# A transformer block kernel: Gelu's table fetched ahead, its casts as own steps, reciprocals in two transfers, all steps on one line of slots

### Which function is being tuned?

```python
shift_a, scale_a, gate_a, shift_m, scale_m, gate_m = split(silu(c) @ W_mod + b_mod, 6)
qkv = (_ln(x) * (1 + scale_a) + shift_a) @ W_qkv + b_qkv            # NH = 16 heads of 16
x = x + gate_a * (softmax(q k^T * hd**-0.5) v @ W_proj + b_proj)
q_c = _ln(x) @ W_qc + b_qc;  k_c, v_c = split(_ln(context) @ W_kvc + b_kvc, 2)
x = x + (softmax(q_c k_c^T * hd**-0.5) v_c @ W_cproj + b_cproj)
h = gelu((_ln(x) * (1 + scale_m) + shift_m) @ W_mlp1 + b_mlp1)      # 256 -> 1024, tanh form
out = x + gate_m * (h @ W_mlp2 + b_mlp2)
```

### What was edited?

ScalarE's Gelu step now begins with a one-column Gelu on a scratch tile, ahead of its waits. Its four casts (`g_hi_0` to `g_hi_3`) leave the step and get slots of their own; the wait for the previous batch's mlp2 goes with the first of them. The values' output is laid out so that the eight transfers that bring the reciprocals back become two. The slots are one running line over all batches (`moment`, `Timeline`) in place of iterations, with the predecessor in a bank or a walk looked up on that line. Nearly every step has a new slot and most products a new bank; the two walks keep their places (`AHEAD` is empty), which before were constants. The slots loop now begins two slots before iteration -1 for `load_x`. No operation on data is added or dropped but the one-column Gelu.

```diff
 
 PLAN = {
-    "load_x": (-1, 0, 0), "ln1": (-1, 0, 4), "norm1": (-1, 0, 6), "t1": (-1, 0, 8), "t1_hi": (-1, 0, 9),
-    "t1_lo": (-1, 0, 10), "q": (-1, 1, 1), "q_hi": (-1, 1, 3), "q_lo": (-1, 1, 4), "stack_q": (-1, 1, 8),
-    "k": (-1, 1, 6), "k_hi": (-1, 1, 6), "k_lo": (-1, 1, 8), "stack_k": (-1, 1, 10), "v": (0, 0, 7),
-    "v_hi": (0, 0, 8), "split_self": (0, 0, 15), "m_self": (0, 1, 0), "m_copy_self": (0, 1, 0),
-    "o_gather_self": (1, 0, 13), "o_recip_self": (1, 0, 13), "r_out_self": (1, 0, 14), "r_back_self": (1, 0, 14),
-    "o_norm_self": (1, 0, 14), "o_hi_self": (1, 1, 4), "o_lo_self": (1, 1, 7), "rows_a": (0, 1, 7),
-    "xr": (0, 1, 12), "proj": (1, 1, 9), "x2": (1, 1, 11), "x2_add": (1, 1, 11), "ln2": (1, 1, 13),
-    "norm2": (1, 1, 14), "t2": (2, 0, 1), "t2_hi": (2, 0, 1), "t2_lo": (2, 0, 2), "qc": (2, 0, 5),
-    "qc_hi": (2, 0, 5), "qc_lo": (2, 0, 6), "stack_qc": (2, 0, 8), "xc": (3, 1, 10), "load_c": (0, 0, 14),
-    "lnc": (0, 0, 15), "normc": (0, 1, 7), "tc": (1, 0, 14), "tc_hi": (1, 0, 14), "tc_lo": (1, 0, 15),
-    "kc": (1, 1, 3), "kc_hi": (1, 1, 7), "kc_lo": (1, 1, 9), "stack_kc": (2, 0, 5), "vc": (2, 0, 10),
-    "vc_hi": (2, 0, 11), "split_cross": (3, 0, 0), "m_cross": (3, 0, 0), "m_copy_cross": (3, 0, 2),
-    "o_gather_cross": (3, 1, 10), "o_recip_cross": (3, 1, 13), "r_out_cross": (3, 1, 13),
-    "r_back_cross": (4, 0, 1), "o_norm_cross": (4, 0, 1), "o_hi_cross": (4, 0, 4), "o_lo_cross": (4, 0, 4),
-    "cproj": (4, 0, 6), "x3": (4, 0, 7), "ln3": (4, 0, 9), "norm3": (4, 0, 12), "rows_b": (3, 1, 4),
-    "t3": (4, 0, 13), "t3_hi": (4, 0, 13), "t3_lo": (4, 0, 14), "xm": (4, 0, 13), "mlp1_0": (4, 1, 0),
-    "mlp1_1": (4, 1, 1), "mlp1_2": (4, 1, 1), "mlp1_3": (4, 1, 1), "gelu": (4, 1, 0), "g_lo_0": (4, 1, 6),
-    "g_lo_1": (4, 1, 6), "g_lo_2": (4, 1, 6), "g_lo_3": (4, 1, 7), "mlp2_0": (4, 1, 10), "mlp2_1": (4, 1, 12),
-    "mlp2_2": (4, 1, 14), "mlp2_3": (5, 0, 2), "y": (5, 0, 4), "y_add": (5, 0, 4), "store": (5, 1, 3),
+    "max_self": (0, 0, 0), "exp_self": (0, 1, 6), "max_cross": (2, 1, 0), "exp_cross": (3, 0, 6),
+    "load_x": (-2, 1, 14), "ln1": (-1, 0, 0), "norm1": (-1, 0, 5), "t1": (-1, 0, 9), "t1_hi": (-1, 0, 9),
+    "t1_lo": (-1, 0, 10), "q": (-1, 0, 14), "q_hi": (-1, 0, 15), "q_lo": (-1, 0, 15), "stack_q": (-1, 1, 5),
+    "k": (-1, 1, 2), "k_hi": (-1, 1, 2), "k_lo": (-1, 1, 6), "stack_k": (-1, 1, 6), "v": (-1, 1, 10),
+    "v_hi": (-1, 1, 11), "split_self": (0, 0, 15), "m_self": (0, 1, 1), "m_copy_self": (0, 1, 1),
+    "o_gather_self": (1, 0, 11), "o_recip_self": (1, 0, 12), "r_out_self": (1, 0, 12), "r_back_self": (1, 0, 14),
+    "o_norm_self": (1, 1, 1), "o_hi_self": (1, 1, 3), "o_lo_self": (1, 1, 4), "rows_a": (0, 0, 2),
+    "xr": (0, 1, 14), "proj": (1, 1, 6), "x2": (1, 1, 8), "x2_add": (1, 1, 13), "ln2": (1, 1, 13),
+    "norm2": (2, 0, 1), "t2": (2, 0, 2), "t2_hi": (2, 0, 2), "t2_lo": (2, 0, 2), "qc": (2, 0, 4),
+    "qc_hi": (2, 0, 5), "qc_lo": (2, 0, 6), "stack_qc": (2, 0, 6), "xc": (2, 0, 13), "load_c": (-1, 1, 13),
+    "lnc": (0, 1, 3), "normc": (0, 1, 4), "tc": (1, 0, 9), "tc_hi": (1, 0, 14), "tc_lo": (1, 1, 0),
+    "kc": (1, 1, 3), "kc_hi": (1, 1, 14), "kc_lo": (2, 0, 2), "stack_kc": (2, 0, 3), "vc": (2, 0, 10),
+    "vc_hi": (2, 0, 10), "split_cross": (3, 0, 0), "m_cross": (3, 0, 1), "m_copy_cross": (3, 0, 2),
+    "o_gather_cross": (3, 1, 9), "o_recip_cross": (3, 1, 13), "r_out_cross": (3, 1, 13), "r_back_cross": (4, 0, 0),
+    "o_norm_cross": (4, 0, 2), "o_hi_cross": (4, 0, 3), "o_lo_cross": (4, 0, 5), "cproj": (4, 0, 6),
+    "x3": (4, 0, 7), "ln3": (4, 0, 9), "norm3": (4, 0, 9), "rows_b": (4, 0, 9), "t3": (4, 0, 13),
+    "t3_hi": (4, 0, 13), "t3_lo": (4, 0, 14), "xm": (4, 1, 0), "mlp1_0": (4, 1, 0), "mlp1_1": (4, 1, 0),
+    "mlp1_2": (4, 1, 0), "mlp1_3": (4, 1, 0), "gelu": (4, 1, 0), "g_hi_0": (4, 1, 5), "g_hi_1": (4, 1, 7),
+    "g_hi_2": (4, 1, 7), "g_hi_3": (4, 1, 9), "g_lo_0": (4, 1, 6), "g_lo_1": (4, 1, 7), "g_lo_2": (4, 1, 10),
+    "g_lo_3": (4, 1, 11), "mlp2_0": (4, 1, 12), "mlp2_1": (4, 1, 14), "mlp2_2": (5, 0, 1), "mlp2_3": (5, 0, 3),
+    "y": (5, 0, 5), "y_add": (5, 0, 5), "store": (6, 0, 1),
 }
 
 BANK = {
-    "m_self": 2, "m_cross": 0, "qc": 2, "cproj": 0, "tc": 0, "kc": 1, "t3": 1, "mlp1_0": 1, "mlp1_1": 0,
-    "mlp1_2": 2, "mlp1_3": 1, "vc": 1, "t1": 0, "proj": 0, "mlp2": 1, "q": 0, "k": 2, "v": 1, "t2": 2,
+    "m_self": 0, "m_cross": 2, "qc": 2, "cproj": 0, "tc": 1, "kc": 0, "t3": 0, "mlp1_0": 0, "mlp1_1": 2,
+    "mlp1_2": 1, "mlp1_3": 2, "vc": 2, "t1": 0, "proj": 2, "mlp2": 1, "q": 2, "k": 1, "v": 1, "t2": 2,
 }
 
-DENSE = {n: BANK[n] for n in sorted(BANK, key=lambda n: PLAN["mlp2_0" if n == "mlp2" else n][1:])}
-MAX_LAG = {"self": 0, "cross": 2}
-EXP_LAG = {"self": 0, "cross": 3}
-EXP_START = 6
+AHEAD = {}
+
+PE_ORDER = ("m_self", "m_cross", "qc", "cproj", "tc", "kc", "t3", "mlp1_0", "mlp1_1", "mlp1_2", "mlp1_3", "vc", "t1",
+            "proj", "mlp2", "q", "k", "v", "t2")
 AV_AFTER = 6
...
+def moment(step, n):
+
+    lag, half, slot = PLAN[step]
+    return ((n + lag) * 2 + half) * TILES + slot - AHEAD.get(n, {}).get(step, 0)
+
+
+class Timeline:
+
+
+    def __init__(self, batches, kinds):
+        self.steps, self.max, self.exp, self.av = {}, {}, {}, {}
+        for n in range(batches):
+            b = Batch(n)
+            for kind in kinds:
+                for t in range(0, TILES, 2):
+                    self.max[moment(f"max_{kind}", n) + t] = (kind, b, t)
+                    self.exp[moment(f"exp_{kind}", n) + t] = (kind, b, t)
+                for g in range(4):
+                    self.av[moment(f"exp_{kind}", n) + AV_AFTER + 4 * g] = (kind, b, g)
+            for step in PLAN:
+                if step[:4] not in ("max_", "exp_"):
+                    self.steps[step, moment(step, n)] = b
...
+
+        def predecessors(turns):
+            turns = [t[1:] for t in sorted(turns)]
+            return dict(zip(turns[1:], turns))
+
+        every = [(kind, n) for kind in kinds for n in range(batches)]
+        self.max_before = predecessors((moment(f"max_{k}", n), k, n) for k, n in every)
+        self.exp_before = predecessors((moment(f"exp_{k}", n), k, n) for k, n in every)
+        self.tenant_before = {}
+        for bank in set(BANK.values()):
+            self.tenant_before.update({unit[1:]: before[1:] for unit, before in predecessors(
+                (moment("mlp2_0" if u == "mlp2" else u, n), i, u, n)
+                for i, u in enumerate(PE_ORDER) if BANK[u] == bank for n in range(batches)).items()})
+        self.first = min(at for _, at in self.steps)
+        self.last = max(max(at for _, at in self.steps), max(self.av))
...
+    line = Timeline(NB, KINDS)
+
+    def slots(at, late_setup, last_setup=None):
+
+        for slot in range(line.first, line.last + 1):
+            if slot == 0:
                 late_setup()
+            if slot == 2 * TILES and last_setup:
                 last_setup()
+            at(slot, lambda step: line.steps.get((step, slot)))
...
-        r_dram = {k: dram(f"r_dram_{k}", [2, 4, 2, 2, T]) for k in KINDS}
+        r_dram = {k: dram(f"r_dram_{k}", [2, 4, 2, C * T]) for k in KINDS}
...
-                nc.sync.dma_start(o_d[kind][:], o_sb[kind][1:P:32].rearrange("p i (a e) -> p (i a) e", e=32)
+                nc.sync.dma_start(o_d[kind][:], o_sb[kind][1:P:32].rearrange("p g (a e) -> p (g a) e", e=32)
                                   ).then_inc(o_d_in[kind][b.u], 16)
                 sp_wait(ot_lo[kind], b.n)
                 for g in range(2):
-                    nc.sync.dma_start(o_n[kind][64 * g:64 * g + 64], o_sb[kind][0:P:2, :, g * T:(g + 1) * T]
+                    nc.sync.dma_start(o_n[kind][64 * g:64 * g + 64], o_sb[kind][0:P:2, g]
                                       ).then_inc(o_n_in[kind][b.u], 16)
 
             def r_store(b, kind):
                 sp_wait(o_recip[kind], b.n + 1)
-                flat = r_dram[kind][b.u].rearrange("j i g (a e) -> (j i g a) e", e=32)
+                flat = r_dram[kind][b.u].rearrange("j g (a e) -> (j g a) e", e=32)
                 nc.sync.dma_start(flat, o_r[kind][:]).then_inc(r_out[kind][b.u], 16)
 
             def r_fetch(b, kind):
                 sp_wait(r_out[kind][b.u], dmas(b, 1))
                 sp_wait(o_mult[kind], b.n)
                 for g in range(2):
-                    for j in range(4):
-                        src = r_dram[kind][b.u, j, :, g]
-                        (i_step, i_n), (e_step, e_n) = [tuple(v) for v in src.ap]
-                        nc.sync.dma_start(o_rb[kind][64 * g + HD * j:64 * g + HD * j + HD],
-                                          bass.AP(tensor=src.tensor, offset=src.offset,
-                                                  ap=[[0, HD], [i_step, i_n], [e_step, e_n]])).then_inc(o_rb_in[kind][b.u], 16)
+                    rows = r_dram[kind][b.u, :, g]
+                    (j_step, j_n), (e_step, e_n) = [tuple(v) for v in rows.ap]
```

(201 more changed lines are left out.)

421 lines of the change are left out of this document (135 added, 286 removed).

### What did one profiled run look like?

One profiled execution on the slowest core, in us unless ns is written; L12 is line 12 of the kernel. 1 busy time (PEld: TensorE's weight loads), 2 busy tenths in 40 slices (PEclk: granted clock), 3 DMA queues, 4 the chain that ended last, 5 costly groups with the idle time before them and its releaser, 6 DMA issues.

```text
span 1631.3 us, 40543 instructions
## 1 busy us (share of the span) xinstructions
PE 1406.4 (86%) x15090; PEld 918.4 (56%) x15090; DVE 1145.2 (70%) x2477; ACT 1130.6 (69%) x2343; POOL 718.4 (44%) x1005
## 2 busy tenths in 40 slices
PE   3477899989999899999999999999999998988764
PEld 1234466666666666666665666666666566655433
DVE  4657877777887777777788777777778877765411
ACT  3144687877777777787777778777777777776541
POOL 2232345454455445445445544544544544543222
PEclk8678999999999999999999999999999999999877
DMA  5122333233233233233323333323232323321100
GB/s 157 51 74 74 94 92 90 91 89 95 81 97 92 86 89 96 87 90 90 93 86 96 89 90 90 95 90 88 90 99 81 95 85 90 86 74 59 44 28 20
DMA packets 166118, 138.08 MB, mean 85 GB/s; under 512 B 45921, under 2 KB 156674, under 8 KB 165922
## 3 DMA queue, kind: packets, MB, share of 16 engines
q1 hardware_dynamic: 165922, 135.48, 27.9%
HBM read 56.60 MB, written 9.57 MB: 41 GB/s over the span
## 4 chain that ended last, share of the span: by engine, by line
PE 33%; SPq 20%; ACT 20%; DMA 11%; DVE 8%; issue 5%; POOL 3%; POOLq 0%; ACTq 0%; DVEq 0%
SPq L436 12%; PE o_ps L678 8%; SPq L469 6%; ACT G L835 6%; PE dense_ps L351 5%; PE max_ps L643 4%; PE dense_ps L353 4%; PE dense_ps L352 4%; DMA r_dram_cross<-o_r_cross 4%; DMA o_rb_cross<-r_dram_cross 3%; ACT g_split L789 3%; DVE mx_self L1002 3%; PE exp_ps L660 3%; ACT probs L804 3%; PE dense_ps L585 3%
## 5 line engine op out<-in xcount | busy, mean ns | idle before, releaser
L804 ACT ACTIVATE probs<-exp_ps 128x512 f32<-128x512 f32 x1024 | 558.1, 602 | 247.8 <-PE exp_ps L660 244.6
L1002 DVE TENSOR_REDUCE mx_cross<-max_ps 128x2 f32<-128x512 f32 x512 | 328.4, 683 | 202.6 <-PE max_ps L643 198.4
L1002 DVE TENSOR_REDUCE mx_self<-max_ps 128x2 f32<-128x512 f32 x512 | 329.0, 684 | 62.6 <-PE max_ps L643 59.3
L1110 POOL TENSOR_TENSOR o_n_self<-o_n_self,o_rb_self 128x512 f32<-128x512 f32 x32 | 40.6, 1269 | 267.1 <-DMA o_rb_self<-r_dram_self 267.1
L1143 POOL TENSOR_TENSOR g_split<-G,g_split 128x512 f16<-128x512 f32 x128 | 144.7, 1156 | 28.2 <-ACT g_split L789 26.6
L660 PE MATMUL exp_ps<-q_stack_cross,k_stack_cross 50*128 50x256 f16 x1024 | 100.7, 274 | 63.8 <-ACT probs L804 55.4
L351 PE MATMUL dense_ps<-mlp_hi,g_split 128*128 128x256 f16 x512 | 141.9, 277 | 6.4 <-POOL g_split L1143 3.9
L678 PE MATMUL o_ps<-probs,V_cross 128*32 128x256 f32 x2048 | 141.9, 396 | 0.6 <-ACT o_sb_cross L812 0.6
L351 PE MATMUL dense_ps<-xt,mlp_hi 128*128 128x256 f16 x512 | 140.7, 275 | 1.9 <-DVE xt L964 1.9
L678 PE MATMUL o_ps<-probs,V_self 128*32 128x256 f32 x2048 | 142.2, 397 | 0.0
L352 PE MATMUL dense_ps<-mlp_lo,g_split 128*128 128x256 f16 x512 | 140.7, 275 | 0.0
(11 more groups left out here) (212 smaller groups left out, 3351.3 us busy)
## 6 DMA issues: line engine op xcount, KB each, us to landing
q_stack_self<-split_q SPq DMA_DIRECT2D x192, 64.0 KB, 2.6
k_stack_self<-split_k SPq DMA_DIRECT2D x192, 64.0 KB, 2.5
k_stack_cross<-split_kc SPq DMA_DIRECT2D x192, 64.0 KB, 2.6
q_stack_cross<-split_qc SPq DMA_DIRECT2D x192, 64.0 KB, 2.6
X<-in_x SPq DMA_DIRECT2D x32, 256.0 KB, 2.8
Ctx<-in_ctx SPq DMA_DIRECT2D x32, 256.0 KB, 3.0
rows_a<-rows_a_dram SPq DMA_DIRECT2D x32, 256.0 KB, 4.1
o_n_self<-o_sb_self SPq DMA_DIRECT2D x64, 128.0 KB, 3.0
```

The costliest lines, as they stand in the source:

```text
L804: nc.scalar.activation(probs[:, (t + ab) % 8], exp_ps[:, ab], ACT.Exp).then_inc(exp_taken[kind], 1)
L1002: nc.vector.tensor_reduce(mx[kind][:, :, ab, t // 2], max_ps[:, ab].rearrange("p (q k) -> p q k", q=2), AX_X, ALU.max).then_inc(max_taken[ ...
```

### How fast was the old version?

| | before |
|---|---|
| time, median of 3 runs | 1634.08 us (1629.98 to 1639.45) |
| profiled execution | 1633.06 us, span 1631.3 us |
| busy: TensorE matmul | 1406.4 us (86%) |
| busy: VectorE | 1145.2 us (70%) |
| busy: ScalarE | 1130.6 us (69%) |
| busy: GpSimd | 718.4 us (44%) |
| mean granted TensorE clock | 0.958 of full |
| HBM traffic over the span | 41 GB/s |

### What was expected?

TensorE was taken to bound the kernel's middle. Per batch 0.4 us of exp wait and 0.2 of ot_cross wait, 19 us in all, plus 3 in the drain: 1634 - 22 = 1612 us, 8 in 10 between 1580 and 1644.

### What happened to the run time?

New time over old: 0.9616, so faster.

The changed kernel takes 1570.6 us (median of 4 runs, 1565.23 to 1577.15) against 1632.0 us for the kernel before: ratio 0.9616, 95% interval 0.9587 to 0.9645. That is 61 us less; 22 were forecast.

What follows compares the result with a forecast made beforehand.

Steps and rivals of the forecast that it cites:

- TensorE bounds the middle, with 3.2 us of idle time a batch: In the kernel's middle: TensorE is busy 185.6 to 186.5 of every 200 us; a 44.4 us batch has 3.2 idle.
- 0.4 us of the exp wait come back by the Gelu part: ScalarE's Gelu block: table load ahead and casts moved out give back 0.4 of 1.4 us exp wait per batch.
- The casts still have to be paid later: On ScalarE: four casts, 2.5 us a batch, leave the Gelu block but still cost time, so not all is gained.
- Two transfers for eight bring the outputs 2.5 us sooner: Reciprocals' transfers: issuing falls from 3.58 to about 1 us, twice per batch; outputs reach their projections about 2.5 us sooner.
- In the drain about 3 us once: At the end of the run, a latency chain: about 3 us saved once.
- The many moved steps are taken as neutral: New slots across the kernel: no gain or loss counted, only the width of the range.
- A stall at t2 or qc, 1646 us: t2 one slot behind norm2, qc two behind t2: 0.9 us TensorE stall there or at a bank; slower 0.24.

### Why the prediction had the direction right and missed the size

The kernel got faster by 61 us (1632.0 to 1570.6 us, ratio 0.9616, interval 0.9587 to 0.9645). The prediction was 1612 us with a range of 1580 to 1644, so the direction held and the time fell outside the range.

**The main cause.** The work is the same; what TensorE waits for each batch is less. In the middle of the run its idle time fell from 3.2 to 1.5 us a batch and the pace from 44.6 to 43.1 us. Two parts make it. The new slots and banks without the Gelu part took 1606.0 us (ratio 0.9844), 25 us of the gain. The Gelu part on the new slots (the casts at late slots, the table fetched ahead) is worth the other 37 us (0.9844 to 0.9616). TensorE's waits from 400 to 1200 us of one traced execution each, in us, say what each part took away:

| kernel | time (ratio) | exp matmuls, for ScalarE | of these behind the Gelu block | maxima, for VectorE | mlp1_3, for its bank | projection, for ot_cross | idle in all |
|---|---|---|---|---|---|---|---|
| before | 1632.0 (1) | 25.6 | 25.6 | 17.2 | none | 9.4 | 57.5 |
| new slots, Gelu step as before | 1606.0 (0.984) | 28.5 | 20.6 | 4.3 | 8.8 | none | 41.8 |
| new slots, table ahead, casts at early slots | 1592.6 (0.972) | 28.0 | 20.7 | 8.6 | none | none | 38.6 |
| new slots, casts at late slots, table not ahead | 1595.3 (0.979) | 13.9 | none | 13.4 | 8.4 | none | 37.0 |
| changed kernel | 1570.6 (0.962) | 15.2 | none | 12.1 | none | none | 28.5 |

The slots took away the wait for ot_cross and most of the waits for the maxima. The late casts took away the stall of the exp matmuls behind the Gelus. The table ahead took away mlp1_3's wait for the Gelus of mlp1_1.

**"TensorE bounds the middle, with 3.2 us of idle time a batch": right,** and so was the list of what it waits for. The forecast took back only 0.6 of it, though; 1.5 to 1.7 us came back.

**"0.4 us of the exp wait come back by the Gelu part": the term that failed, by its size and in part by its way.** The step counted the table's 1.16 us and the casts' 2.5 us and then credited 0.4 us of the 3.7, 13 us in all, since the casts are paid later; the Gelu part gave 37. The stall behind the Gelus, 1.42 us a batch before, went whole. But it went by the place of the casts, not by a shorter block. The time from the last exponential ahead of the Gelus to the first behind them is 9.2 us before, 8.8 with the new slots alone, 7.9 with the casts moved as well and 7.2 with the table ahead too (means); it is also 7.2 us with the casts at the early slots, and there the stall is as large as with the Gelu step of before (20.7 and 20.6 us in 800). The table's part did come, but by another wait than the one forecast: with the one-column Gelu alone taken out the kernel took 1595.3 us (ratio 0.9792), 29 us more by the ratios (22 to 35 by their intervals), while the exp wait did not grow (13.9 us against 15.2) and mlp1_3 waited 8.4 us for its bank. The traces show less than 29: 0.5 us of idle time a batch, 15 us over 31 batches. The casts moved late, with the table still late, are 8 us (0.9844 to 0.9792), hardly more than the intervals leave open. ScalarE's average of 69% busy says nothing of such a stretch. The Trainium skill, page "ScalarE: Activation LUTs", section "What ACT_TABLE_LOAD costs", puts a table load at about 1283 ns plus a drain of about 1380 ns. The trace agrees on the 1283 ns. A drain of that length doesn't show: in the kernel before a load begins at 808.78 us and takes 1.28, and the first Gelu starts at 810.07, right behind it; the measurement decides.

**"The casts still have to be paid later": right, and their place decides.** With the casts at slots 2 to 5, in the midst of the first exponentials behind the Gelus, in place of 5 to 9, the kernel took 1592.6 us (ratio 0.9719), 17 us more by the ratios. The exp wait is 12.8 us larger in 800, and the waits for the maxima are 3.5 us smaller.

**"Two transfers for eight bring the outputs 2.5 us sooner": wrong.** With eight transfers in the changed kernel it took 1568.1 us against 1570.6 with two, the same within the intervals. The estimate took issuing time for latency. Two transfers are issued in 1.24 us and not 3.58, but from the first issue to the use of the data it takes 6.5 us for cross and 5.5 for self with two, 5.1 and 5.2 with eight (medians). Each of the eight lands 1.8 us (median) after its own issue, the early ones while the later are issued. That the wait of the projection for ot_cross disappeared was the slots' doing, as it was also gone with the new slots and no Gelu part. All 15 exp waits that are left in the changed kernel from 400 to 1200 us stand right behind ScalarE's wait for the cross output, which ends this way of the cross reciprocals.

**"In the drain about 3 us once": near in size, not shown by its cause.** The drain took 192.3 us before and 186.8 after. In one trace each, it took 180.2 us with eight transfers and 192.4 with the Gelu step as before, so the two transfers are not what shortened it.

**"The many moved steps are taken as neutral": wrong, the second large miss.** They are worth 25 us alone, by the waits for VectorE's maxima (17.2 to 4.3 us in 800) and for ot_cross (9.4 to none). They also are what makes the Gelu part pay. On the old slots, with the casts at 2 to 5 and the two transfers, it made the kernel slower: 1653.7 us, ratio 1.0135. One step of the new order stands out in a run: q's product, moved ahead of the Gelu block. In the changed kernel it stands where the kernel before stalled 0.67 us ahead of a cross maximum, leaves only a short transposition between mlp1 and the exp matmuls, and lets SyncE stack q early. With q's product, cast and low half put back alone the changed kernel took 1730.8 us (ratio 1.0573). This shows that the new plan needs it, not that it is worth 160 us: the rest of the plan is laid around it.

**"A stall at t2 or qc, 1646 us": it didn't come.** Neither has a line among TensorE's waits of the changed kernel from 700 to 1100 us. The price was a little high for its own terms: 0.9 us in 32 batches is 29 us, and with the 22 us forecast back that makes 1641.

**Left open:** which of the moved slots and banks give the 25 us, as they were only tried together; what the early gathers would give, as the run that tried them made TensorE wait for the stacking (1804.6 us); how much the table alone would give on the old slots, which was not run, and what share of the loss there is the casts' place or q's. Two runs on the old slots with late casts, with q late and early, took 1787.6 and 1802.0 us and can't answer: in GpSimd's order the late subtractions came behind other steps, mlp2 stood 3.7 us for them each batch, and TensorE came back at a granted clock of 0.50.

### What carries over to other kernels?

Find the places at which the busiest engine stands for another one, and list its waits by place for every variant, not only their sum. Here a shorter Gelu block did not shorten the stall behind it (20.6 us with a block of 8.8 us, 20.7 with one of 7.2); keeping the casts out of the first exponentials behind the block did. A table load that can run while its engine would wait anyway is cheap to move, and what it frees can be another wait than the one in view. When a step is freed, look at what comes next in the order of each in-order engine and queue, the transfer queue too: the same edit was worth 37 us in one order and lost time in another. Here fewer, larger transfers saved issuing time, not latency.

### What did the runs show of the hardware that was not expected?

Broadcasting the same 256 KB from DRAM over the partitions took, from the first issue to its use, 5.1 us (cross) and 5.2 us (self) in eight transfers and 6.5 and 5.5 us in two (medians of the batches from 400 to 1200 us, same plan and layout). Fewer transfers did not land sooner.

In these runs a stall of TensorE was paid twice. Where it stood 4.7 us for a stacking transfer, the next 5 us were busy through at a granted clock of 0.60; where it stood 3.7 us for GpSimd, it came back at 0.50, the 1.2 GHz level; and 1.75 us of waiting, in a stretch in which it was busy 0.50 of 2 us, was followed by 2 us at 0.50. The runs in which this comes back every batch have a mean clock of 0.90 to 0.95 and lie 6 to 11% above the kernel before. The changed kernel, whose longest wait in its middle stayed at about 2 us, kept 0.99 to 1.00 there in windows of 200 us. The Trainium skill, page "TensorE: Matmul & The Clock Gate", Part 1, section "What's actually happening", has the throttled clock as the default that activity releases. The traces agree: behind the wait of 1.75 us TensorE was busy throughout, and the clock went from 0.50 back to 1.00.
